# Moments of two LayerNorms by bn_aggr on VectorE, small 128x4 arithmetic moved to GpSimd, in a fused SSM and FFN block

### What is the reference?

```python
# x: (32, 256, 128) f32
def _layernorm(x, eps=1e-5):                      # both norms
    m = jnp.mean(x, -1, keepdims=True); v = jnp.var(x, -1, keepdims=True)
    return (x - m) / jnp.sqrt(v + eps)

def ssm(x, ...):                                  # on the normed x, state size 16
    u  = silu(conv3(x, conv_w))
    B, C = split(u @ W_bc + b_bc)
    dt = softplus((u @ W_dt + b_dt) @ W_dtp + b_dtp)
    h_t = exp(A dt) * h_(t-1) + dt * B * x        # scan over 256 positions
    return sum_n C h + x * Dcoeff

def ffn(x, ...):                                  # ternary weights, hidden 512
    h = layer_norm(x, ln1_g, ln1_b) @ w1.T + b1
    h = layer_norm(gelu(h), ln2_g, ln2_b)         # the norm of the tail
    return h @ w2.T + b2

x = x + ssm(_layernorm(x)); x = x + ffn(_layernorm(x))
```

### What was edited?

VectorE's seven small operations per norm become four bn_aggr, one for each 128 tokens, which write mean and variance side by side; they stand at one place behind a scan, where the old ones stood at three places. GpSimd negates the mean, scales the variance and adds eps, raises it to -0.5, and z is now (x - mean) * rstd. In the tail VectorE keeps only the sum over the four hidden groups (now of terms that TensorE has scaled by 1/512 each), and GpSimd makes square, difference and eps before its power; the first two stand behind the product of pair 5, the last two behind that of pair 6, where the power stood behind pair 5.

```diff
@@ -166,9 +167,10 @@
         xb = sb("xb", [P, TT, P])
         x2 = sb("x2", [P, 2, TT, P])
         stats_f = sb("stats_f", [P, TT, 6])
-        mom_f = sb("mom_f", [P, 7, TT])
+        mom_f = sb("mom_f", [P, TT, 2])
+        var_f = sb("var_f", [P, TT])
+        minus_mean_f = sb("minus_mean_f", [P, TT])
         rstd_f = sb("rstd_f", [P, TT])
-        shift_f = sb("shift_f", [P, TT])
         z = sb("z", [P, TT, P])
         zT = sb("zT", [P, 2, NB, SEQ + 2])
         u = sb("u", [P, 2, CHUNK])
@@ -184,9 +186,10 @@
         gated = sb("gated", [P, 4, QUAD, CHUNK])
         y_sb = sb("y_sb", [P, CHUNK])
         stats_b = sb("stats_b", [P, TT, 6])
-        mom_b = sb("mom_b", [P, 7, TT])
+        mom_b = sb("mom_b", [P, TT, 2])
+        var_b = sb("var_b", [P, TT])
+        minus_mean_b = sb("minus_mean_b", [P, TT])
         rstd_b = sb("rstd_b", [P, TT])
-        shift_b = sb("shift_b", [P, TT])
         zz = sb("zz", [P, TT, P])
         zzT = sb("zzT", [P, CHUNK])
         x2c = sb("x2c", [P, TT, P])
@@ -194,7 +197,8 @@
         hid_sq = sb("hid_sq", [P, HC, CHUNK])
         ffnT = sb("ffnT", [P, CHUNK])
         sums = sb("sums", [P, CHUNK])
-        mom_t = sb("mom_t", [P, 5, TT])
+        mom_t = sb("mom_t", [P, 2, TT])
+        var_t = sb("var_t", [P, 3, TT])
         rstd_t = sb("rstd_t", [P, TT])
         ob = sb("ob", [P, 2, TT, P])
@@ -219,7 +223,7 @@
         s_out = [sem("out_stored0"), sem("out_stored1")]
         s_rep = [sem("rep_loaded0"), sem("rep_loaded1")]
         s_fstat, s_frstd, s_z = sem("front_stats"), sem("front_rstd"), sem("z_ready")
-        s_fshift, s_bshift = sem("front_shift"), sem("back_shift")
+        s_fvar, s_bvar, s_tvar = sem("front_var"), sem("back_var"), sem("tail_var")
         s_ztps, s_zt, s_conv, s_u = sem("zT_psum"), sem("zT_ready"), sem("conv_psum"), sem("u_ready")
         s_preps, s_cps = sem("pre_psum"), sem("C_psum")
         s_abs, s_exp, s_ln = sem("abs_ready"), sem("exp_ready"), sem("ln_ready")
@@ -350,11 +354,12 @@
             g.memset(gather[:, :], 1.0)
             g.memset(ones[:, :], 1.0)
             g.memset(minus_half[:, :], -0.5)
+            g.memset(minus_one[:, :], -1.0)
             g.memset(pick_sum[:, :, :], 0.0)
             g.memset(avg[:, :], 1.0 / HID).then_inc(s_pool, 1)
             pool.wait_ge(s_pool, 1)
             for n in range(2):
-                g.memset(pick_sum[:, n, 16 * n:16 * n + 16], 1.0)
+                g.memset(pick_sum[:, n, 16 * n:16 * n + 16], 1.0 / HID)
             g.affine_select(out=ident[:, :], in_=ident[:, :], compare_op=ALU.not_equal, fill=1.0,
                             base=0, pattern=[[-1, P]], channel_multiplier=1).then_inc(s_pool, 1)
@@ -371,43 +376,54 @@
                 qt = h_t.base % 2
                 def norm_rstd():
-                    wait(pool, s_fstat, h_n.times(4, 4))
-                    wait(pool, s_z, h_n.times(1, 0))
-                    g.tensor_tensor(rstd_f[:, :], mom_f[:, 6], minus_half[:, :], ALU.pow).then_inc(s_frstd, 1)
+                    wait(pool, s_fstat, h_n.times(2, 2))
+                    g.tensor_tensor(minus_mean_f[:, :], mom_f[:, :, 0], minus_one[:, :], ALU.mult)
+                    g.tensor_scalar(var_f[:, :], mom_f[:, :, 1], 1.0, EPS, ALU.mult, ALU.add).then_inc(s_fvar, 1)
+                    wait(pool, s_fvar, h_n.times(1, 1))
+                    g.tensor_tensor(rstd_f[:, :], var_f[:, :], minus_half[:, :], ALU.pow).then_inc(s_frstd, 1)
+
+                def norm_ready():
                     wait(pool, s_frstd, h_n.times(1, 1))
-                    g.tensor_tensor(shift_f[:, :], mom_f[:, 4], rstd_f[:, :], ALU.mult).then_inc(s_fshift, 1)
-
-                def norm_ready():
-                    wait(pool, s_fshift, h_n.times(1, 1))
                     wait(pool, s_ztps, h_n.times(1, 0))
                 def norm_z():
                     for n in range(TT):
-                        last = g.tensor_scalar(z[:, n], xf[:, h_n.base % 2, n], rstd_f[:, n:n + 1],
-                                               shift_f[:, n:n + 1], ALU.mult, ALU.add)
+                        last = g.tensor_scalar(z[:, n], xf[:, h_n.base % 2, n], minus_mean_f[:, n:n + 1],
+                                               rstd_f[:, n:n + 1], ALU.add, ALU.mult)
                     last.then_inc(s_z, 1)
                 def rstd_back():
-                    wait(pool, s_bstat, h_b.times(4, 4))
-                    wait(pool, s_zz, h_b.times(1, 0))
-                    g.tensor_tensor(rstd_b[:, :], mom_b[:, 6], minus_half[:, :], ALU.pow).then_inc(s_brstd, 1)
+                    wait(pool, s_bstat, h_b.times(2, 2))
+                    g.tensor_tensor(minus_mean_b[:, :], mom_b[:, :, 0], minus_one[:, :], ALU.mult)
+                    g.tensor_scalar(var_b[:, :], mom_b[:, :, 1], 1.0 + EPS, EPS * EPS, ALU.mult,
+                                    ALU.add).then_inc(s_bvar, 1)
+                    wait(pool, s_bvar, h_b.times(1, 1))
+                    g.tensor_tensor(rstd_b[:, :], var_b[:, :], minus_half[:, :], ALU.pow).then_inc(s_brstd, 1)
+
+                def back_ready():
                     wait(pool, s_brstd, h_b.times(1, 1))
-                    g.tensor_tensor(shift_b[:, :], mom_b[:, 4], rstd_b[:, :], ALU.mult).then_inc(s_bshift, 1)
-
-                def back_ready():
-                    wait(pool, s_bshift, h_b.times(1, 1))
                     wait(pool, s_zztps, h_b.times(1, 0))
                 def back_zz():
                     for n in range(TT):
-                        last = g.tensor_scalar(zz[:, n], x2[:, h_b.base % 2, n], rstd_b[:, n:n + 1],
-                                               shift_b[:, n:n + 1], ALU.mult, ALU.add)
+                        last = g.tensor_scalar(zz[:, n], x2[:, h_b.base % 2, n], minus_mean_b[:, n:n + 1],
+                                               rstd_b[:, n:n + 1], ALU.add, ALU.mult)
                     last.then_inc(s_zz, 1)
+                def tail_variance():
+                    wait(pool, s_tstat, h_t.times(1, 1))
+                    g.tensor_tensor(var_t[:, 0], mom_t[:, 0], mom_t[:, 0], ALU.mult).then_inc(s_tvar, 1)
+                    wait(pool, s_tvar, h_t.times(3, 1))
+                    g.tensor_tensor(var_t[:, 1], mom_t[:, 1], var_t[:, 0], ALU.subtract).then_inc(s_tvar, 1)
+
+                def tail_ready():
+                    wait(pool, s_tvar, h_t.times(3, 2))
+
                 def rstd_tail():
-                    wait(pool, s_tstat, h_t.times(4, 4))
+                    g.tensor_scalar(var_t[:, 2], var_t[:, 1], 0.0, EPS, ALU.max, ALU.add).then_inc(s_tvar, 1)
                     wait(pool, s_res, h_t.times(1, 0))
-                    g.tensor_tensor(rstd_t[:, :], mom_t[:, 4], minus_half[:, :], ALU.pow).then_inc(s_trstd, 1)
+                    wait(pool, s_tvar, h_t.times(3, 3))
+                    g.tensor_tensor(rstd_t[:, :], var_t[:, 2], minus_half[:, :], ALU.pow).then_inc(s_trstd, 1)
                 def residual_const():
@@ -429,6 +445,8 @@
                         norm_ready()
                     if pair == at["zz"] and live(s, BACK):
                         back_ready()
+                    if pair == at["rstd_tail"] + 1 and live(s, TAIL):
+                        tail_ready()
                     if live(s, SCAN):
                         wait(pool, s_state, s.times(BLOCKS, 2 * pair + 2))
                         if pair % 2 == 0:
@@ -444,12 +462,14 @@
                         norm_z()
                     if pair == at["zz"] and live(s, BACK):
                         back_zz()
+                    if pair == at["rstd_tail"] + 1 and live(s, TAIL):
+                        rstd_tail()
                     if pair == at["residual_const"] and live(s, TAIL):
                         residual_const()
                     if pair == at["rstd_back"] and live(s, BACK):
                         rstd_back()
                     if pair == at["rstd_tail"] and live(s, TAIL):
-                        rstd_tail()
+                        tail_variance()
             steps(step, pool)
@@ -686,32 +706,23 @@
                     v.tensor_tensor_scan(state[:, (k // 2) % 4, k % 2], decay[:, k % DECAYS],
                                          driven[drive_bank(k)][:, :], 0.0, ALU.mult, ALU.add).then_inc(s_state, 1)
-                def moments(n, stats, m, done, normed, h, scale, plus):
-
-
-
-                    wait(dve, done, h.times(4, n + 1))
-                    if n == 1:
-                        wait(dve, normed, h.times(1, 0))
-                    if n == 0:
-                        v.tensor_tensor(m[:, 0], stats[:, :, 1], stats[:, :, 4], ALU.add)
-                        v.tensor_tensor(m[:, 1], stats[:, :, 1], stats[:, :, 4], ALU.subtract)
-                        v.tensor_tensor(m[:, 2], stats[:, :, 2], stats[:, :, 5], ALU.add).then_inc(done, 1)
-                    elif n == 1:
-                        v.tensor_scalar(m[:, 4], m[:, 0], -0.5, None, ALU.mult)
```

(75 more changed lines are left out.)

### What does the profiler show before the change?

The page is one execution under the profiler, slowest core; times in us unless marked ns, Lnnn a source line. Parts: engine busy times, 40 slices in busy tenths (PEclk is TensorE's granted clock), DMA queues, the critical chain, the costliest instruction groups (busy, mean ns, idle before and its releaser), DMA issues. The chain is left out here.

```text
span 642.5 us, 7528 instructions
## 1 busy us (share of the span) xinstructions
PE 479.2 (75%) x1696; PEld 172.7 (27%) x1696; DVE 585.9 (91%) x1076; ACT 398.7 (62%) x579; POOL 431.3 (67%) x367
## 2 busy tenths in 40 slices
PE   3816566678777988776877787787778897686795
PEld 2402121222323332222223232322223232222232
DVE  6439999999999999999999999999999999999721
ACT  2564746485767758594857758485857758465353
POOL 3208577776868686977868686978868686676731
PEclk9866877688999888898899988788889879788999
DMA  2456272636345270726355370816354361711001
GB/s 68 67 147 135 97 142 90 133 99 129 103 89 159 38 210 4 174 69 132 114 98 149 48 199 9 176 61 133 114 108 139 59 172 13 185 35 34 16 17 33
DMA packets 37702, 64.24 MB, mean 100 GB/s; under 512 B 2473, under 2 KB 27058, under 8 KB 35634
## 3 DMA queue, kind: packets, MB, share of 16 engines
q1 hardware_dynamic: 37682, 64.02, 42.5%
HBM read 25.74 MB, written 4.72 MB: 47 GB/s over the span
## 5 line engine op out<-in xcount | busy, mean ns | idle before, releaser
L438 POOL TENSOR_TENSOR gated<-state,C_rep 128x1024 f32<-128x1024 f32 x128 | 300.4, 2361 | 63.3 <-DVE state L686 62.9
L686 DVE TENSOR_TENSOR_SCAN state<-decay,driven 128x512 f32<-128x512 f32 x256 | 301.6, 1207 | 0.3 <-issue 0.3
L482 ACT ACTIVATE decay<-rep,neg_a 128x510 f32<-128x510 f32 x256 | 175.4, 713 | 50.3 <-DVE state L686 43.9
L677 DVE SCALAR_TENSOR_TENSOR driven<-B_ps,consts,rep 128x512 f32<-128x512 f32 x256 | 179.0, 745 | 13.4 <-DMA rep<-drive_in 13.4
L846 PE MATMUL B_ps<-u,w_B 128*128 128x512 f32 x128 | 87.7, 773 | 39.4 <-DVE driven L677 39.4
L853 PE MATMUL y_ps<-gated,gather 128*32 128x512 f32 x512 | 82.1, 719 | 42.5 <-POOL gated L438 42.5
L376 POOL TENSOR_TENSOR rstd_f<-mom_f,minus_half 128x4 f32<-128x4 f32 x16 | 16.1, 1008 | 116.3 <-DVE mom_f L705 116.3
L904 PE MATMUL side<-zzT,w1g 128*128 128x512 f32 x128 | 70.8, 662 | 13.0 <-DVE x L737 6.5
L924 PE MATMUL side<-hid,w2c 128*128 128x512 f32 x128 | 62.0, 608 | 0.0
L531 ACT ACTIVATE hid<-side,bias 128x512 f32<-128x512 f32 x64 | 41.4, 686 | 20.8 <-PE side L904 20.2
L884 PE MATMUL side<-zT,diag_conv 128*128 128x512 f32 x96 | 51.8, 660 | 1.4 <-ACT zT L514 1.4
(11 more groups left out here) (114 smaller groups left out, 580.1 us busy)
## 6 DMA issues: line engine op xcount, KB each, us to landing
rep<-drive_in SPq DMA_DIRECT2D x64, 512.0 KB, 8.4
C_rep<-c_dram SPq DMA_DIRECT2D x16, 1024.0 KB, 5.6
xf<-x SPq DMA_DIRECT2D x16, 256.0 KB, 5.6
xb<-x SPq DMA_DIRECT2D x16, 256.0 KB, 5.7
out<-ob SPq DMA_DIRECT2D x16, 256.0 KB, 5.6
consts<-cols SPq DMA_DIRECT2D x1, 512.0 KB
c_dram<-c_rows SPq DMA_DIRECT2D x16, 32.0 KB, 6.4
consts<-cols SPq DMA_DIRECT2D x1, 36.0 KB
```

What stands on the lines that cost most here:

```text
L438: g.tensor_tensor(gated[:, pair // 2, 2 * (pair % 2):2 * (pair % 2) + 2, :], state[:, pair % 4, :, :], C_rep[:, q, pair // 2, :].unsqueeze ...
L482: a.activation(starts(decay[:, k % DECAYS]), starts(rep[:, m.base % 2, k % GROUPS, 0]), ACT.Exp, scale=neg_a[:, k:k + 1]).then_inc(s_decay, 1)
L677: v.scalar_tensor_tensor(driven[drive_bank(k)][:, :], B_ps[n % 2][:, :], col("bB")[:, n:n + 1], rep[:, m.base % 2, k % GROUPS, 1], ALU.add ...
L686: v.tensor_tensor_scan(state[:, (k // 2) % 4, k % 2], decay[:, k % DECAYS], driven[drive_bank(k)][:, :], 0.0, ALU.mult, ALU.add).then_inc( ...
```

### How long did it take before?

| | |
|---|---|
| time before, median of 3 runs | 645.9 us (644.82 to 645.93) |
| the profiled execution: time, span | 644.27 us, 642.5 us |
| mean granted TensorE clock, share of full speed | 0.877 |
| VectorE (DVE) busy | 585.9 us, 91% |
| GpSimd (POOL) busy | 431.3 us, 67% |
| ScalarE (ACT) busy | 398.7 us, 62% |
| TensorE (PE) busy | 479.2 us, 75% |
| scan, L686, x256 | 301.6 us, 1207 ns each |
| product `driven`, L677, x256 | 179.0 us, 745 ns each |
| GpSimd's product `gated`, L438, x128 | 300.4 us, 2361 ns each |
| GpSimd's `zz`, L403, x64 | 27.8 us, 450 ns each |

### Faster or slower?

Run time stayed within half a per cent, up by 0.27%.

The changed kernel takes 646.4 us against 644.7 us (medians of 13 runs each); the ratio is 1.0027, 95% interval 1.0016 to 1.0037. It is slower by 0.3%, where 640 us had been forecast. One step of the loop, from residual to residual, took 323.3 us / 9 = 35.93 us before and takes 327.1 us / 9 = 36.34 us now.

What follows compares the result with a forecast made beforehand. VectorE, busy 91% of the span, was taken to bound the kernel. Saving 0.49 and 0.25 us a step, less 0.3 of waiting, gave net 0.4, over 15 steps 6 us: 640 us, range 631 to 651.

Steps and rivals of the forecast that it cites:

- the saving between scan 9 (of a step's scans 0 to 15) and the tail's result turns into a wait: VectorE from the ninth scan to the tail's result: the 1.2 us saved there becomes a wait for GpSimd's rstd.
- the handovers of that chain: GpSimd's chain from the product at 379.69 to the tail's rstd: 11.8 us of instructions, 12.1 with handovers.
- the forecast gain of 0.4: Net saving per step: 0.74 us kept on VectorE, against 0.3 us of drive_in's waiting.
- 0.25 us saved in the first norm: First norm on VectorE: seven small operations go, about 0.55 us, and four bn_aggr add 0.3, leaving 0.25 a step.
- the 0.49 that was counted: Second norm, ahead of the ninth scan: three small VectorE operations go, saving 0.49 us a step from start to start.
- drive_in waits for GpSimd, 0.3 us a step: drive_in's second product on VectorE waits for one or two small GpSimd operations of the first norm, 0.3 us a step.
- its rival, the kernel at 650 us because drive_in waits for the power: drive_in's product waits for the whole GpSimd power too, 1.0 us or more a step; 650 us; slower given 0.28.

### Why was the prediction wrong?

**The main cause.** The change took 29.0 us of busy time from VectorE, which bounds the kernel (585.9 to 556.9 us), and gave 26.7 us of it back as VectorE's wait for the tail's rstd, in 14 steps of about 1.9 us; before, that wait was 1.2 us. Another 5.1 us went into waits for bn_stats ahead of two scans of each loop step. The change puts the tail's rstd at the end of a GpSimd chain behind three products (2.4 us each) and the second norm's power; before, it stood behind two. With the tail's last two operations put ahead of the third product, and nearly the same work on GpSimd (459.1 us busy against 460.4; the variance is no longer clamped at 0), the wait was gone but for 2.1 us in one place, and the kernel took 622.3 us, 3.5% less than before (645.3 us beside it). With the tail's part of the change alone, the kernel took 660.2 us; with the norms' part alone, 636.1.

**Right: the saving between scan 9 (of a step's scans 0 to 15) and the tail's result turns into a wait.** The prediction laid out GpSimd's chain and said that VectorE would wait at its end, so that only what is saved outside that stretch stays. That is what the trace shows: in the step read here VectorE's work in that stretch is 1.2 us shorter, as forecast, the stretch itself is 0.7 longer, and the wait is the sum of the two, 1.91 us.

**Wrong: the handovers of that chain.** From GpSimd's first product behind scan 9 to the result, the prediction took 11.8 us of instructions and 0.3 of handovers (idle time between one instruction's end and the next one's start), and so a result no later than before. The instructions measured 11.91, the handovers 0.82, the chain 12.73. Before, the same stretch took 12.04. This is 0.7 us more in each step of the loop, and alone turns the forecast gain of 0.4 into a loss. A small operation on GpSimd starts 0.07 to 0.09 us after the small one before it has ended, also where it doesn't need it (the scaled variance behind the negated mean, 0.07); ahead of two products it is 0.16 and 0.23, and from rstd to the result 0.13.

**Wrong: 0.25 us saved in the first norm.** All of the first norm's work on VectorE lies between the starts of scans 0 and 2. VectorE before, then after:

```profile
394.06 1.21 DVE L686 TENSOR_TENSOR_SCAN state<-decay,driven 128x512 f32<-128x512 f32 x1
...
400.35 2.33 DVE L686 TENSOR_TENSOR_SCAN state<-decay,driven 128x512 f32<-128x512 f32 x2
```

```profile
393.71 1.21 DVE L706 TENSOR_TENSOR_SCAN state<-decay,driven 128x512 f32<-128x512 f32 x1
...
400.00 2.32 DVE L706 TENSOR_TENSOR_SCAN state<-decay,driven 128x512 f32<-128x512 f32 x2
```

It took 6.29 us before and 6.29 after: nothing saved. The three small operations between bn_stats and scan 1, 0.24 us, were replaced by 0.29 us of idle time: the wait for bn_stats now stands directly ahead of the scan. Ahead of scan 9 the same gap, 0.19 to 0.28 us, took a part of the 0.49 that was counted: from the start of scan 8 to that of scan 9 it is 377.24 - 374.35 = 2.89 us after and 378.32 - 375.11 = 3.21 before, 0.32 less. The line of scan 8 before:

```profile
375.11 1.21 DVE L686 TENSOR_TENSOR_SCAN state<-decay,driven 128x512 f32<-128x512 f32 x1
```

With the waits moved behind these scans a step took 0.70 us less than with the change, and the kernel 637.8 us. Over the loop's ten steps the two stretches were then 0.39 and 0.67 us shorter than before, more than the 0.25 and 0.49 forecast: the saving was there, and the place of the wait took it.

**Wrong: drive_in waits for GpSimd, 0.3 us a step; and its rival, the kernel at 650 us because drive_in waits for the power.** The two engines do meet there, but VectorE comes first and GpSimd waits: drive_in's second operation, the product, lasts 0.69 us as before, and GpSimd's two small operations last 0.56 and 0.65 us, each ending 0.06 us after one of drive_in's two operations. With the same operations started behind drive_in the first lasts 0.20. GpSimd had stood idle for 3.99 us ahead of them, so it costs nothing. The price feared is real where GpSimd starts first: in the one step in which that product lasted 2.75 us before and 2.74 after, GpSimd's product had started 0.54 us ahead of it. The Trainium skill, page "SBUF — State Buffer", section "SBUF: two separate sides", says that a VectorE operation with two SBUF inputs and a GpSimd operation that reads SBUF exclude one another, and that whichever starts first keeps the port pair that the two share; here the trace agrees, with 0.56 against 0.20 us for the one that came second.

**The sum.** Forecast: -0.49 - 0.25 + 0.3 = -0.4 us a step. Measured, as means over the loop's ten steps: -0.35 ahead of scan 9, +0.74 from there to the result, +0.03 from the result to scan 0, and 0 in the first norm, drive_in included: the step went from 35.93 to 36.34 us, +0.41. The two steps that run before any tail is live gained instead, 1.4 us each (34.1 to 32.7), and so most of ten loop steps of +0.41 is cancelled; the whole is +0.3%.

### What carries over to other kernels?

Work taken from the bounding engine is worth what it moves at the next point where that engine waits for another: write down the other engine's whole chain up to that point, with its handovers, and put the operation that ends it ahead of any long work that nobody is waiting for. Here one product of 2.4 us standing in front of the power was the difference between +0.3% and -3.5%. In this loop, small operations between bn_stats and a scan filled time in which the scan would have waited, so taking them out gained nothing ahead of scan 1 until the wait itself moved to where its answer had arrived.

### What did the runs show of the hardware?

**In the loop, a wait on the engine's own result costs more directly ahead of a scan.** In the first steps, written out ahead of the loop, the changed kernel's scan 9 starts 0.04 us after bn_stats has ended:

```profile
93.20 0.87 DVE L753 BATCH_NORM_STATS2 stats_b<-x 128x6 f32<-128x128 f32 x4
94.11 1.22 DVE L706 TENSOR_TENSOR_SCAN state<-decay,driven 128x512 f32<-128x512 f32 x1
```

In the loop the same pair leaves 0.19 to 0.28 us idle, and the waits of 0.3 us at most occur ten times, which is the number of the loop's steps. The loop alone doesn't do it: the kernel before waits for bn_stats in the same ten steps, and there the small operation behind it starts 0.03 us after its end, at 396.07 in this step:

```profile
395.19 0.85 DVE L719 BATCH_NORM_STATS2 stats_f<-xf 128x6 f32<-128x128 f32 x4
```

In the changed kernel a second wait and the scan's own waits follow instead, and in the loop they compare with values that come from the loop counter; that working these out behind the wait takes the time is argued, not shown. That the wait's place decides is shown by the 0.70 us a step that moving it gave.

**GpSimd's power doesn't hold VectorE off as its product does.** In the run with the norms' part alone, a VectorE operation with two SBUF inputs lasted 0.96 us under GpSimd's product, until that ended, and one of the same form took 0.13 us in the middle of a power of 1.02 us; it took 0.13 us in each of the 13 steps in which it fell into the power, and 0.16 where GpSimd was idle. The Trainium skill, page "SBUF — State Buffer", section "SBUF: two separate sides", says that the instruction that starts first has the port pair for its whole length; for the product the trace agrees (0.96 us), for the power it doesn't (0.13 us), and the measurement decides.
